# Second attention with its narrow diagonal groups spread out, and the first attention's queries and keys stored once as float32

## The chip, the cores and the metric

The program runs on one NeuronCore of a Trainium2 chip. The time is the device time of one launch in microseconds, compared by medians of several runs. PE is TensorE, ACT ScalarE, DVE VectorE, POOL GpSimd, SP the SyncE queue that issues every DMA here.

## The reference, cut to what matters

Two transformer layers on x of (4, 2048, 256), each `x + attention(xn) + ffn(xn)`. In the first layer the "attention" is a linear recurrence and the "ffn" is a mixture of attention heads (the program's first attention), in the second they are a causal attention (the program's second attention) and a gated feed-forward:

```python
# first layer: 4 of 16 heads of 64, chosen per sequence by a router, no mask
Qk = take_along_axis(Q, idx, axis=1) * g      # Kk, Vk likewise
attn = softmax(einsum('bksd,bktd->bkst', Qk, Kk) / sqrt(64))
out = einsum('bkst,bktd->bksd', attn, Vk) @ Wo + bo
# second layer: 16 heads of 16, causal
scores = einsum('bhid,bhjd->bhij', Qh, Kh) / sqrt(16)
scores = scores * causal - 1e10 * (1 - causal)
vals = einsum('bhij,bhjd->bhid', softmax(scores), Vh) @ W_o + b_o
```

## The kernel before

The program is a chain of stages, each a block in which every engine runs its own loop and waits on semaphores: `recurrence`, `route` (picks the heads), `project0` (queries, keys and values of the picked heads), `attend0` (first attention), `between` (output of layer one, projections of layer two, feed-forward), `attend1` (second attention), `close`. Loops are written by `pipelined`, which unrolls a few steps and lets an engine's body look at steps ahead or behind (`at(1)`, `at(-1)`). Intermediates go through device memory.

**Two parts of a number.** Matrix products that must keep float32 accuracy use float32r operands: a value is split into a rounded high part (a copy into a float32r tile) and a low part (value minus high part), and a product is three passes, high by high, high by low, low by high.

**`project0`** (L440 to L599) walks over 16 steps: 4 sequences (a "batch" below) of 4 blocks of 512 tokens. Per step PE makes 4 products of 128x512 for queries (o = 0, 1) and keys (o = 2, 3), and one of 128x1024 for the values. ACT adds the bias and writes the high part of each (L564), then DVE makes the low part from the same bank (L593); a bank is free when DVE is done. SP stores high and low parts and the values, 512 KB a store, five stores a step (L509, L511), from tiles of two slots: the evacuations of step t wait for the stores of step t - 2. SP also loads the next batch's weights, twelve small transfers each in the steps q = 1 and q = 2, in the queue ahead of that step's stores (L490 to L496). At a batch's start ACT rounds the new weights (L553) and DVE makes their low parts (L576).

**`attend0`** (L602 to L958) handles 8 units of two heads, 4 query blocks of 512 each. A unit is loaded by five 1 MB transfers: high and low parts of queries and keys, and the values (L704, L705), four steps ahead of its use and after the unit two before is done. In step t PE works, per key tile x of 16: three passes of scores and one row with minus the maximum (L751), two "chunks" that give row maxima of step t + 2 (L761, read by DVE at L885), and in four bursts the products with the values (L774). ACT does 32 exponentials a step (L836). The sums of the exponentials are POOL's for 12 of 16 key tiles (L862), DVE's for 4 (L899).

**`attend1`** (L1380 to L1673) handles 16 units of four heads. A unit is 40 groups, a group being one query block q (512 queries) and one key tile kt (128 keys) of all four heads: q has 4(q + 1) groups. Of these the last four cross the diagonal: kt = 4q keeps all 512 columns, the next three are narrow, 384, 256 and 128 columns (`off`). The table `GROUPS` sets their order, kt ascending:

```python
GROUPS = [(q, kt) for q in range(QB) for kt in range(S * (q + 1))]
```

In body g PE makes the last score of group g - 1, the first of g, two pairs of maximum products for the group 22 further on (`LEAD` = 44 pairs, L1518, with two mask products L1524 where the pair touches the diagonal), the middle scores of g (L1546), and the products of g - 1 with the values, accumulated over the block (L1559). Scores go through 3 banks, pairs through 2. ACT exponentiates each score (L1596), POOL zeroes what lies above the diagonal in the four diagonal groups (L1631), DVE reduces each pair to row maxima (L1649). After a block's last group ACT copies the sum out (L1606), and PE's first product of the next block waits for that. The order of the pairs has its own table, `PAIRS`.

## Time and profile before

| | |
|---|---|
| median of 3 runs | 4080.28 us (4079.29 to 4083.32) |
| the profiled execution | 4081.63 us, span 4079.80 us |
| `project0` | about 200 to 396 us of the span |
| `attend0` | about 396 to 1735 us |
| `between` | about 1735 to 2199 us |
| `attend1` | about 2199 to 3989 us |
| granted clock of PE, mean | 0.918 |

The profile gives each engine's busy time and, for the idle time in front of an instruction, what released it. PE's granted clock has two levels, 2.4 GHz (1.0 in the rows) and 1.2 GHz (0.5); a stretch in between is a mixture.

### The profile page before, as it was taken

Reading aid. Unit: us, or ns where it says so; the run is one execution under the profiler, and the core shown is the slowest. Engines: PE = TensorE matmul, PEld = TensorE weight load, DVE = VectorE, ACT = ScalarE, POOL = GpSimd, SP = SyncE. Lnnn points to the kernel's source line nnn. Section 1 sums busy time; section 2 is a strip of 40 time slices with the busy share of each in tenths; the row PEclk is TensorE's granted clock in tenths of the full one; section 3 lists DMA queues with packets and bytes.
Section 4 is the critical chain, followed back from the end, with each engine's and each line's share of the span. In section 5 each row is a group of like instructions: output and inputs, shape, how many; then the busy total and the mean of one; then the engine's idle time right before and its main releaser. Section 6 shows DMA issues by size and latency. Waiting matters only on the chain. (4 is left out here: it accounts for less than half of the span.)

```text
span 4079.8 us, 78702 instructions
## 1 busy us (share of the span) xinstructions
PE 3747.7 (92%) x24496; PEld 2060.4 (51%) x24496; DVE 2926.3 (72%) x4028; ACT 2264.2 (55%) x4267; POOL 1450.3 (36%) x1846
## 2 busy tenths in 40 slices
PE   6667699999999999789997999999999999999997
PEld 3366355555555555478884444444444444444436
DVE  7744788788878888256666878887877787878821
ACT  6733255455455554434341777776766676767761
POOL 1100377777777777633331111111111111111110
PEclk9888799999999999989997999998988999989978
DMA  4358201101101100145555233333333333322107
GB/s 135 118 182 300 71 9 58 60 7 61 60 7 61 58 9 9 44 159 199 192 194 121 35 48 48 48 48 48 48 49 47 49 48 49 48 33 44 25 6 251
DMA packets 252831, 314.65 MB, mean 77 GB/s; under 512 B 65914, under 2 KB 193018, under 8 KB 240122
## 3 DMA queue, kind: packets, MB, share of 16 engines
q1 hardware_dynamic: 252410, 309.43, 29.3%
q8 instruction: 216, 3.54, 0.4%
q14 instruction: 205, 1.68, 0.1%
HBM read 166.11 MB, written 134.22 MB: 74 GB/s over the span
## 5 line engine op out<-in xcount | busy, mean ns | idle before, releaser
L1649 DVE TENSOR_REDUCE attend_part<-attend_item_ps 128x2 f32<-128x1024 f32 (+3 forms) x1280 | 1301.7, 1060 | 335.9 <-PE attend_item_ps L1518 240.2
L1596 ACT ACTIVATE attend_probs<-attend_score_ps 128x512 f32<-128x512 f32 (+3 forms) x2560 | 1196.2, 536 | 575.9 <-PE attend_score_ps L1546 568.6
L862 POOL TENSOR_TENSOR attend_sum_p<-attend_sum_p,attend_probs 128x512 f32<-128x512 f32 x640 | 886.9, 1413 | 229.8 <-ACT attend_probs L836 223.1
L836 ACT ACTIVATE attend_probs<-attend_score_ps,attend_scale_u 128x512 f32<-128x512 f32 x1024 | 624.9, 684 | 581.4 <-PE attend_score_ps L751 575.3
L1631 POOL TENSOR_SCALAR_AFFINE_SELECT attend_probs<-attend_probs 128x128 f32<-128x128 f32 x1024 | 290.2, 292 | 1489.5 <-ACT attend_probs L1596 1472.4
L885 DVE TENSOR_REDUCE attend_part<-attend_item_ps 128x1 f32<-128x512 f32 x1024 | 657.1, 685 | 122.5 <-PE attend_item_ps L761 117.8
L774 PE MATMUL attend_pv_ps<-attend_probs,attend_v 128*64 128x512 f32 x2048 | 467.7, 598 | 0.0
L1546 PE MATMUL attend_score_ps<-attend_qs,attend_ks 49*128 49x512 f32 (+3 forms) x1280 | 397.9, 486 | 13.6 <-ACT attend_probs L1596 11.1
L1546 PE MATMUL attend_score_ps<-first_qs,first_ks 49*128 49x512 f32 (+3 forms) x1280 | 380.0, 471 | 19.9 <-issue 16.9
L1546 PEld LDWEIGHTS attend_score_ps<-attend_qs,attend_ks 49*128 49x128 f32 x1280 | 188.8, 205 | 329.4 <-ACT attend_probs L1596 283.9
L1559 PE MATMUL attend_pv_ps<-attend_probs,attend_v 128*32 128x512 f32 (+3 forms) x2560 | 336.3, 601 | 7.1 <-POOL attend_probs L1631 1.3
L1546 PEld LDWEIGHTS attend_score_ps<-first_qs,first_ks 49*128 49x128 f32 x1280 | 180.3, 198 | 312.0 <-ACT attend_probs L1596 277.6
L1559 PE MATMUL attend_pv_ps<-attend_probs,first_v 128*32 128x512 f32 (+3 forms) x2560 | 324.7, 581 | 6.4 <-ACT attend_probs L1596 1.7
L761 PE MATMUL attend_item_ps<-attend_k_hi,attend_q_hi 64*128 64x512 f32 x1024 | 263.7, 480 | 55.8 <-DVE attend_part L885 28.6
L1518 PE MATMUL attend_item_ps<-first_ks,first_qs 48*128 48x512 f32 (+3 forms) x1280 | 266.2, 441 | 36.5 <-DVE attend_part L1649 23.4
L1518 PE MATMUL attend_item_ps<-attend_ks,attend_qs 48*128 48x512 f32 (+3 forms) x1280 | 254.3, 423 | 12.1 <-DVE attend_part L1649 9.1
L774 PEld LDWEIGHTS attend_pv_ps<-attend_probs,attend_v 128*64 128x64 f32 x2048 | 135.6, 136 | 251.7 <-issue 200.7
L751 PE MATMUL attend_score_ps<-attend_q_hi,attend_k_hi 64*128 64x512 f32 x1024 | 239.2, 445 | 6.9 <-ACT attend_probs L836 3.5
L751 PE MATMUL attend_score_ps<-attend_minus,attend_unit_row 64*128 64x512 f32 x1024 | 214.0, 400 | 0.0
L751 PE MATMUL attend_score_ps<-attend_q_hi,attend_k_lo 64*128 64x512 f32 x1024 | 213.3, 398 | 0.0
L751 PE MATMUL attend_score_ps<-attend_q_lo,attend_k_hi 64*128 64x512 f32 x1024 | 213.0, 398 | 0.0
L761 PEld LDWEIGHTS attend_item_ps<-attend_k_hi,attend_q_hi 64*128 64x128 f32 x1024 | 120.8, 195 | 165.1 <-DVE attend_part L885 125.7
(211 smaller groups left out, 4794.4 us busy)
## 6 DMA issues: line engine op xcount, KB each, us to landing
qk_hi<-project_hi SPq DMA_DIRECT2D x32, 512.0 KB, 4.2
qk_lo<-project_lo SPq DMA_DIRECT2D x32, 512.0 KB, 5.3
attend_v<-v SPq DMA_DIRECT2D x16, 1024.0 KB, 19.7
parts<-between_hi SPq DMA_DIRECT2D x32, 512.0 KB, 3.4
parts<-between_lo SPq DMA_DIRECT2D x32, 512.0 KB, 4.4
v<-between_vs SPq DMA_DIRECT2D x64, 256.0 KB, 3.0
first_qs<-parts SPq DMA_DIRECT2D x48, 256.0 KB, 9.1
first_ks<-parts SPq DMA_DIRECT2D x48, 256.0 KB, 18.9
```

The source lines that it names most:

```text
L751: mm = e.matmul(score_ps[:, y % BANKS], lhs, rhs, start=(n == 0), stop=(n == 3))
L761: e.matmul(item_ps[:, slot], q_hi[rows, s.side, s.q * BLOCK + j * P:s.q * BLOCK + (j + 1) * P], k_hi[rows, s.side, kc * BLOCK:(kc + 1) * B ...
L774: mm = e.matmul(pv_ps[w * DH0:(w + 1) * DH0, :], v[:, s.side, x, w * DH0:(w + 1) * DH0], probs[:, x % RING, w], start=(x == 0), stop=(x == ...
L836: e.activation(probs[:, x % RING, w], score_ps[:, (x * W + w) % BANKS], ACT.Exp, scale=scale_u[:, s.side, w:w + 1]).then_inc(exp_done, 1)
L862: e.tensor_tensor(sum_p[:, s.slot, w], a, probs[:, x % RING, w], ALU.add).then_inc(added_p, 1)
L885: e.tensor_reduce(part[:, w, x // QB, x % QB:x % QB + 1], item_ps[:, slot], AX.X, ALU.max).then_inc(item_read, 1)
L1518: mm = e.matmul(bank[:, w, 0:width], qs[s.slot][rows, u_, tile:tile + P], ks[s.slot][rows, u_, kc * BLOCK:kc * BLOCK + width], start=True, ...
L1546: e.matmul(score_ps[:, x % BANKS, off:], ks[s.slot][rows, h // W, kt * P:(kt + 1) * P], qs[s.slot][rows, h // W, q * BLOCK + off:(q + 1) * ...
L1559: mm = e.matmul(pv_ps[h * HV:(h + 1) * HV, off:], v[s.slot][:, kt, h * HV:(h + 1) * HV], probs[:, (g * G1 + h) % RING, off:], start=(kt == ...
L1596: e.activation(probs[:, x % RING, off:], score_ps[:, x % BANKS, off:], ACT.Exp, scale=DH1 ** -0.5).then_inc(exp_done, 1)
L1631: e.affine_select(out=tile, in_=tile, compare_op=ALU.is_ge, fill=0.0, base=0, pattern=[[1, P]], channel_multiplier=-1).then_inc(masked, 1)
L1649: last = e.tensor_reduce(part[:, u_ * W:(u_ + 1) * W, j, kc], bank[:, :, 0:width], AX.X, ALU.max)
```

## The change

In `attend1` a new function orders the key tiles within a block: the three narrow groups are put between runs of full ones. Block 0 keeps 0, 1, 2, 3; block 1 becomes 0, 5, 1, 6, 2, 7, 3, 4; block 2 becomes 0, 1, 9, 2, 3, 10, 4, 5, 11, 6, 7, 8; block 3 becomes 0, 1, 2, 13, 3, 4, 5, 14, 6, 7, 8, 15, 9, 10, 11, 12. Where the code asked for kt = 0 it now asks for the block's first group. `PAIRS` stays.

In `project0` queries and keys are stored once, as float32: ACT evacuates o = 0 and 2, DVE o = 1 and 3, each with the bias, and three stores a step are left. `attend0` loads them into the tiles of the low parts (three loads of 1 MB a unit); three steps ahead of the unit's first, ACT rounds them into the tiles of the high parts, in eight pieces of 128x512, and POOL subtracts in place to leave the low parts, five pieces two steps ahead and three one step ahead. PE waits for `rounded` before the unit's first chunk and for `rest` before its first pass with a low part.

```diff
@@ project0 @@
-        STORES = 4 + 1
+        STORES = 2 + 1
...
-                    for ready, tile, view in ((hi_ready, hi, hi_v), (lo_ready, lo, lo_v)):
-                        e.wait_ge(ready, (s.t + 1) * 4)
-                        for r in range(2):
-                            e.dma_start(at_step(view, s.b)[s.q, r], tile[:, s.slot, 2 * r:2 * r + 2].bitcast(F32)).then_inc(stored[s.slot], 16)
+                    for r in range(2):
+                        e.wait_ge(even_ready, s.t * 2 + r + 1)
+                        e.wait_ge(odd_ready, s.t * 2 + r + 1)
+                        e.dma_start(at_step(qk_v, s.b)[s.q, r], qk[:, s.slot, 2 * r:2 * r + 2]).then_inc(stored[s.slot], 16)
...
-                    for o in range(4):
-                        e.wait_ge(qk_ready, s.t * 4 + o + 1)
-                        e.activation(hi[:, s.slot, o], qk_ps[:, o], ACT.Identity, bias=bias[:, o:o + 1]).then_inc(hi_ready, 1)
+                    for o in (0, 2):
+                        e.wait_ge(product_ready, s.t * 4 + o + 1)
+                        e.activation(qk[:, s.slot, o], qk_ps[:, o], ACT.Identity, bias=bias[:, o:o + 1]).then_inc(even_ready, 1)
...
-                    for o in range(4):
-                        e.wait_ge(hi_ready, s.t * 4 + o + 1)
-                        e.scalar_tensor_tensor(out=lo[:, s.slot, o], in0=qk_ps[:, o], scalar=bias[:, o:o + 1],
-                                               in1=hi[:, s.slot, o].bitcast(F32), op0=ALU.add, op1=ALU.subtract).then_inc(lo_ready, 1)
+                    for o in (1, 3):
+                        e.wait_ge(product_ready, s.t * 4 + o + 1)
+                        e.tensor_scalar(qk[:, s.slot, o], qk_ps[:, o], bias[:, o:o + 1], None, ALU.add).then_inc(odd_ready, 1)
@@ attend0 @@
-        LOADS = 5
+        LOADS = 3
+        PIECES = 2 * QB
+        PIECES_AT = {2: {2: (0, 0), 4: (0, 1), 6: (0, 2), 8: (0, 3), 10: (1, 0)}, 1: {2: (1, 1), 4: (1, 2), 6: (1, 3)}}
...
-                h, l = at_step(hi_v, s.b), at_step(lo_v, s.b)
-                for dst, src in ((q_hi, h[0]), (k_hi, h[1]), (q_lo, l[0]), (k_lo, l[1])):
-                    e.dma_start(dst[:, i].bitcast(F32), src).then_inc(unit_in[i], 16)
+                for dst, r in ((k_lo, 1), (q_lo, 0)):
+                    e.dma_start(dst[:, i].bitcast(F32), at_step(qk_v, s.b)[r]).then_inc(unit_in[i], 16)
...
+                        if n == 1 and w == 0 and x == 0 and s.q == 0:
+                            e.wait_ge(rest, (s.b + 1) * PIECES)
...
-                if x == 0 and w == 0:
-                    e.wait_ge(unit_in[s.side], (s.uses + 1) * 16 * LOADS)
+                if x == 0 and w == 0 and s.q == 0:
+                    e.wait_ge(rounded, (s.b + 1) * PIECES)
...
+                    if ahead is not None and ahead.q == 0 and x % 2 == 0:
+                        if x == 0:
+                            e.wait_ge(unit_in[ahead.side], (ahead.uses + 1) * 16 * LOADS)
+                        hi, raw = ((k_hi, k_lo), (q_hi, q_lo))[x // 2 // QB]
+                        cols = slice(x // 2 % QB * BLOCK, (x // 2 % QB + 1) * BLOCK)
+                        e.activation(hi[:, ahead.side, cols], raw[:, ahead.side, cols].bitcast(F32), ACT.Copy).then_inc(rounded, 1)
...
+                    for d, unit in parts:
+
+                        if m not in PIECES_AT[d]:
+                            continue
+                        r, n = PIECES_AT[d][m]
+                        hi, raw = ((k_hi, k_lo), (q_hi, q_lo))[r]
+                        tile = raw[:, unit.side, n * BLOCK:(n + 1) * BLOCK]
+                        e.wait_ge(rounded, unit.b * PIECES + r * QB + n + 1)
+                        e.tensor_tensor(tile, tile.bitcast(F32), hi[:, unit.side, n * BLOCK:(n + 1) * BLOCK].bitcast(F32),
+                                        ALU.subtract).then_inc(rest, 1)
@@ attend1 @@
-    GROUPS = [(q, kt) for q in range(QB) for kt in range(S * (q + 1))]
+
+
+    def order(q):
+
+        whole, part = list(range(S * q + 1)), list(range(S * q + 1, S * (q + 1)))
+        gaps = len(part) + 1
+        kts = []
+        for n in range(gaps):
+            kts += whole[n * len(whole) // gaps:(n + 1) * len(whole) // gaps] + part[n:n + 1]
+        return kts if kts[0] == 0 else [0] + [kt for kt in kts if kt != 0]
+
+    GROUPS = [(q, kt) for q in range(QB) for kt in order(q)]
...
+    FIRST = [min(g for g in range(NG) if GROUPS[g][0] == q) for q in range(QB)]
...
-                if kt == 0:
+                if g in FIRST:
                     wait(e, u_ready, s.t * QB + q)
...
-                                  probs[:, (g * G1 + h) % RING, off:], start=(kt == 0), stop=(g == LAST[q]))
+                                  probs[:, (g * G1 + h) % RING, off:], start=(g in FIRST), stop=(g == LAST[q]))
```

How the rows move, at three places. First ACT in `attend1`, over one unit's blocks 1 and 2 (`attend_probs` are the exponentials, `attend_u` is the copy after a block, the width is the group's columns). Before:

```order
L1606 ACTIVATE attend_u<-attend_pv_ps 128x512
L1596 ACTIVATE attend_probs<-attend_score_ps 128x512 x16
L1596 ACTIVATE attend_probs<-attend_score_ps 128x384 x4
L1596 ACTIVATE attend_probs<-attend_score_ps 128x256 x4
L1596 ACTIVATE attend_probs<-attend_score_ps 128x128 x4
L1596 ACTIVATE attend_probs<-attend_score_ps 128x512 x4
L1606 ACTIVATE attend_u<-attend_pv_ps 128x512
L1596 ACTIVATE attend_probs<-attend_score_ps 128x512 x32
L1596 ACTIVATE attend_probs<-attend_score_ps 128x384 x4
L1596 ACTIVATE attend_probs<-attend_score_ps 128x256 x4
L1596 ACTIVATE attend_probs<-attend_score_ps 128x128 x4
L1596 ACTIVATE attend_probs<-attend_score_ps 128x512 x4
```

Now:

```order
L1636 ACTIVATE attend_u<-attend_pv_ps 128x512
L1626 ACTIVATE attend_probs<-attend_score_ps 128x384 x4
L1626 ACTIVATE attend_probs<-attend_score_ps 128x512 x4
L1626 ACTIVATE attend_probs<-attend_score_ps 128x256 x4
L1626 ACTIVATE attend_probs<-attend_score_ps 128x512 x4
L1626 ACTIVATE attend_probs<-attend_score_ps 128x128 x4
L1626 ACTIVATE attend_probs<-attend_score_ps 128x512 x12
L1636 ACTIVATE attend_u<-attend_pv_ps 128x512
L1626 ACTIVATE attend_probs<-attend_score_ps 128x512 x4
L1626 ACTIVATE attend_probs<-attend_score_ps 128x384 x4
L1626 ACTIVATE attend_probs<-attend_score_ps 128x512 x8
L1626 ACTIVATE attend_probs<-attend_score_ps 128x256 x4
```

Both begin with the copy that ends block 0, behind block 1's first group. No two narrow groups are neighbours now, and the group in front of a block's last full run is the 128 column one.

Second, SP in `project0`, the last weight load and the stores of the steps q = 2 and 3 of the first batch, before:

```order
L496 DMA project_stage_bias_v<-in_L_ffn_bv 128x64
L509 DMA qk_hi<-project_hi 128x2x512 x2
L509 DMA qk_lo<-project_lo 128x2x512 x2
L511 DMA v<-project_vs 128x1024
L509 DMA qk_hi<-project_hi 128x2x512 x2
L509 DMA qk_lo<-project_lo 128x2x512 x2
L511 DMA v<-project_vs 128x1024
```

Now:

```order
L496 DMA project_stage_bias_v<-in_L_ffn_bv 128x64
L509 DMA qk<-project_qk 128x2x512 x2
L511 DMA v<-project_vs 128x1024
L509 DMA qk<-project_qk 128x2x512 x2
L511 DMA v<-project_vs 128x1024
```

Two stores of the five a step are gone; the order is kept.

Third, POOL in `attend0`, a step two ahead of the first one of a unit (`attend_sum_p` are the sums of exponentials, `attend_k_lo` and `attend_q_lo` the new subtractions):

```order
L870 TENSOR_TENSOR attend_sum_p<-attend_sum_p,attend_probs 128x512 x2
L879 TENSOR_TENSOR attend_k_lo<-attend_k_lo,attend_k_hi 128x512
L870 TENSOR_TENSOR attend_sum_p<-attend_sum_p,attend_probs 128x512 x4
L879 TENSOR_TENSOR attend_k_lo<-attend_k_lo,attend_k_hi 128x512
L870 TENSOR_TENSOR attend_sum_p<-attend_sum_p,attend_probs 128x512 x4
L879 TENSOR_TENSOR attend_k_lo<-attend_k_lo,attend_k_hi 128x512
L870 TENSOR_TENSOR attend_sum_p<-attend_sum_p,attend_probs 128x512 x4
L879 TENSOR_TENSOR attend_k_lo<-attend_k_lo,attend_k_hi 128x512
L870 TENSOR_TENSOR attend_sum_p<-attend_sum_p,attend_probs 128x512 x4
L879 TENSOR_TENSOR attend_q_lo<-attend_q_lo,attend_q_hi 128x512
L870 TENSOR_TENSOR attend_sum_p<-attend_sum_p,attend_probs 128x512 x2
L870 TENSOR_TENSOR attend_sum_p<-attend_probs 128x512 x2
```

Each subtraction stands behind four additions, or fewer at a step's end; before, these rows were additions alone.

## Rows read from the trace of the kernel before

**Rows 1.** The page: PE's granted clock in 40 equal slices, in tenths.
```profile
PEclk9888799999999999989997999998988999989978
```

**Rows 2.** Windows: length, busy PE, PEld, DVE, ACT, POOL; PEclk, DMA, GB/s.
```profile
500.00:1650.00 1150.00, 1139.52 (x7186) 647.15 (x7184) 923.78 (x1353) 591.22 (x971) 888.15 (x647) 0.99 0.10 35
2251.00:3863.00 1612.00, 1543.78 (x12116) 686.94 (x12113) 1280.82 (x1499) 1142.97 (x2460) 272.30 (x961) 0.92 0.30 45
```

**Rows 3.** Timeline of SP in `project0`: start, duration, instruction.
```profile
248.04 0.95 SPq L509 DMA_DIRECT2D qk_hi<-project_hi  x2
249.04 2.15 SPq L509 DMA_DIRECT2D qk_lo<-project_lo  x2
```

**Rows 4.** Timeline of PE, a batch's first product, in brackets idle before.
```profile
266.82 0.77 PE L474 MATMUL project_qk_ps<-project_x_hi,project_w_hi 128*128 128x512 f32 x1 [5.72 <-DVE project_w_lo L576]
```

**Rows 5.** Timeline of ACT in `project0`: rounding of weights, an evacuation.
```profile
223.83 1.67 ACT L553 ACTIVATE project_w_hi<-project_stage 128x512 fp32r<-128x512 f32 x3 [19.75 <-DMA project_stage_bias_v<-in_L_ffn_bv]
265.14 1.67 ACT L553 ACTIVATE project_w_hi<-project_stage 128x512 fp32r<-128x512 f32 x3 [3.79 <-DMA project_stage_bias_v<-in_L_ffn_bv]
271.62 1.88 ACT L564 ACTIVATE project_hi<-project_qk_ps,project_bias 128x512 fp32r<-128x512 f32 x3 [3.87 <-DMA v<-project_vs]
...
351.84 1.67 ACT L553 ACTIVATE project_w_hi<-project_stage 128x512 fp32r<-128x512 f32 x3 [5.61 <-DMA project_stage_bias_v<-in_L_ffn_bv]
```

**Rows 6.** Timeline at the start of `attend0`: first load issued, first product.
```profile
398.44 0.35 SPq L704 DMA_DIRECT2D attend_q_hi<-qk_hi  x1
...
414.43 0.79 PE L761 MATMUL attend_item_ps<-attend_k_hi,attend_q_hi 64*128 64x512 f32 x2 [24.54 <-DMA attend_v<-v]
```

**Rows 7.** Lines L553 and L1262: count, ns min/median/max, first, last.
```profile
L553 ACT ACTIVATE project_w_hi<-project_stage x12: 614/616/629, 223.8 to 352.9; 128x512 fp32r<-128x512 f32 x12
...
L1262 POOL TENSOR_TENSOR between_xs_lo<-between_xs,between_xs_hi x32: 1090/1263/1278, 1759.1 to 2159.4; 128x512 fp32r<-128x512 f32 x32
```

**Rows 8.** Timeline of PE in `attend1`, value products of two full groups.
```profile
2634.51 1.07 PE L1559 MATMUL attend_pv_ps<-attend_probs,attend_v 128*32 128x512 f32 x8
...
2637.11 1.06 PE L1559 MATMUL attend_pv_ps<-attend_probs,attend_v 128*32 128x512 f32 x8
```

**Rows 9.** The same, last full and next block's first, blocks 1-3.
```profile
2590.34 1.07 PE L1559 MATMUL attend_pv_ps<-attend_probs,attend_v 128*32 128x512 f32 x8
...
2599.63 0.64 PE L1559 MATMUL attend_pv_ps<-attend_probs,attend_v 128*32 128x512 f32 x4
...
3058.37 1.07 PE L1559 MATMUL attend_pv_ps<-attend_probs,attend_v 128*32 128x512 f32 x8
...
3067.13 1.06 PE L1559 MATMUL attend_pv_ps<-attend_probs,attend_v 128*32 128x512 f32 x8
...
3098.44 1.06 PE L1559 MATMUL attend_pv_ps<-attend_probs,attend_v 128*32 128x512 f32 x8
...
3108.37 1.06 PE L1559 MATMUL attend_pv_ps<-attend_probs,first_v 128*32 128x512 f32 x8
```

**Rows 10.** Windows of 14 us at three unit ends; columns as in rows 2.
```profile
3106.00:3120.00 14.00, 12.40 (x109) 5.83 (x109) 12.82 (x18) 10.25 (x26) 4.25 (x15) 1.00 0.96 123
...
3324.00:3338.00 14.00, 13.37 (x84) 6.72 (x78) 10.27 (x12) 7.45 (x19) 4.30 (x16) 0.54 0.95 118
...
3434.00:3448.00 14.00, 13.14 (x88) 6.68 (x80) 10.33 (x13) 9.04 (x23) 4.54 (x16) 0.62 0.95 121
```

**Rows 11.** Timeline of PE as in rows 8, around two unit ends.
```profile
3120.48 1.06 PE L1559 MATMUL attend_pv_ps<-attend_probs,first_v 128*32 128x512 f32 x8
...
3316.64 1.06 PE L1559 MATMUL attend_pv_ps<-attend_probs,attend_v 128*32 128x512 f32 x8
...
3340.13 1.93 PE L1559 MATMUL attend_pv_ps<-attend_probs,first_v 128*32 128x512 f32 x8
...
3343.69 1.06 PE L1559 MATMUL attend_pv_ps<-attend_probs,first_v 128*32 128x512 f32 x8
```

**Rows 12.** Timeline of PE at a unit's end, one of five such waits.
```profile
2775.49 0.41 PE L1546 MATMUL attend_score_ps<-first_qs,first_ks 49*128 49x128 f32 x1 [3.51 <-issue]
```

More of the change, by code:

```diff
@@ L437, in _, with project0 @@
             link(e.tensor_scalar(gate[:], ex[:], norm[:, 0:1], None, ALU.mult))
-def project0(nc, xnT, Wq, Wk, Wv, bq, bk, bv, chosen, qk_hi, qk_lo, v0, passed):
-    hi_v, lo_v = (a.rearrange("r (b o u) d (q n) -> b q r (u d) o n", b=B, o=2, n=BLOCK) for a in (qk_hi, qk_lo))
+def project0(nc, xnT, Wq, Wk, Wv, bq, bk, bv, chosen, qk0, v0, passed):
+    qk_v = qk0.rearrange("r (b o u) d (q n) -> b q r (u d) o n", b=B, o=2, n=BLOCK)
     v0_v = v0.rearrange("b p (q s) e -> b q p s e", s=S)
@@ L528, in body @@
                         e.wait_ge(w_lo_ready, s.b * 3 + o // 2 + 1)
-                    wait(e, lo_ready, (s.t - 1) * 4 + o + 1)
+                    wait(e, (even_ready, odd_ready)[o % 2], (s.t - 1) * 2 + o // 2 + 1)
                     for c in range(C):
@@ L576, in body @@
                         e.tensor_tensor(w_lo[:, n], stage[:, n], w_hi[:, n].bitcast(F32), ALU.subtract).then_inc(w_lo_ready, 1)
-                    wait(e, hi_ready, cur.t * 4)
-                    wait(e, lo_ready, cur.t * 4)
+                    wait(e, even_ready, cur.t * 2)
+                    wait(e, odd_ready, cur.t * 2)
                     e.tensor_copy(bias[:], stage_bias[:]).then_inc(bias_ready, 1)
@@ L599, in _, with attend0 @@
             pipelined(e, NBLK, 4, body)
-def attend0(nc, qk_hi, qk_lo, v0, gates, o0, ident, passed):
+def attend0(nc, qk0, v0, gates, o0, ident, passed):
     W = 2
@@ L613, in attend0 @@
     RING, BANKS, SLOTS = 8, 4, 3
-    hi_v, lo_v = (a.rearrange("r (u w) d n -> u r (w d) n", w=W) for a in (qk_hi, qk_lo))
+    qk_v = qk0.rearrange("r (u w) d n -> u r (w d) n", w=W)
     v0_v = v0.rearrange("b p t (k e) -> b k p t e", k=K0 // W)
@@ L686, in attend0 @@
         gates_in, consts, scaled, staged = sem("gates_in"), sem("consts"), sem("scaled"), sem("staged")
-        unit_in = sem("unit_in", 2)
+        unit_in, rounded, rest = sem("unit_in", 2), sem("rounded"), sem("rest")
         item_ready, item_read = sem("item_ready"), sem("item_read")
@@ L823, in body @@
             def body(at):
-                cur, prev = at(0), at(-1)
+                ahead, cur, prev = at(3), at(0), at(-1)
                 if cur is not None and cur.q == 0:
@@ L842, in body @@
                         e.activation(u[:], pv_ps[:], ACT.Copy).then_inc(u_ready, 1)
-            pipelined(e, n_blocks, 2 * QB, body, ahead=0, behind=1)
+            pipelined(e, n_blocks, 2 * QB, body, ahead=3, behind=1)
         @block.gpsimd
@@ L849, in body @@
                 s = at(0)
-                if s is None:
-                    return
+                parts = [(d, at(d)) for d in (2, 1) if at(d) is not None and at(d).q == 0]
                 for m in range(1, len(by_pool)):
-                    x = by_pool[m]
-                    for w in range(W):
-                        e.wait_ge(exp_done, s.t * N + x * W + w + 1)
-                        if m == 1:
-                            wait(e, summed, (s.t - 2) * W + w + 1)
-                            a = probs[:, by_pool[0] % RING, w]
-                        else:
-                            e.wait_ge(added_p, s.t * NP + (m - 2) * W + w + 1)
-                            a = sum_p[:, s.slot, w]
-                        e.tensor_tensor(sum_p[:, s.slot, w], a, probs[:, x % RING, w], ALU.add).then_inc(added_p, 1)
-            pipelined(e, n_blocks, 2 * QB, body, ahead=0, behind=1)
+                    if s is not None:
+                        x = by_pool[m]
+                        for w in range(W):
+                            e.wait_ge(exp_done, s.t * N + x * W + w + 1)
+                            if m == 1:
+                                wait(e, summed, (s.t - 2) * W + w + 1)
+                                a = probs[:, by_pool[0] % RING, w]
+                            else:
+                                e.wait_ge(added_p, s.t * NP + (m - 2) * W + w + 1)
+                                a = sum_p[:, s.slot, w]
+                            e.tensor_tensor(sum_p[:, s.slot, w], a, probs[:, x % RING, w], ALU.add).then_inc(added_p, 1)
+                    for d, unit in parts:
[7 more added lines that the diff above has]
+                                        ALU.subtract).then_inc(rest, 1)
+            pipelined(e, n_blocks, 2 * QB, body, ahead=2, behind=1)
         @block.vector
@@ L1541, in score @@
                 x = g * G1 + h
-                if kt == 0 and h == 0:
+                if g in FIRST and h == 0:
                     e.wait_ge(row_in[q % 2], (s.t * 2 + q // 2 + 1) * 16 * G1)
@@ L1801, in program @@
             route(nc, means, Wr0, br0, chosen, gates)
-            project0(nc, xnT, Wq0, Wk0, Wv0, bq0, bk0, bv0, chosen, qk_hi, qk_lo, v0, passed)
-        attend0(nc, qk_hi, qk_lo, v0, gates, o0, ident[:], passed)
+            project0(nc, xnT, Wq0, Wk0, Wv0, bq0, bk0, bv0, chosen, qk0, v0, passed)
+        attend0(nc, qk0, v0, gates, o0, ident[:], passed)
         with ExitStack() as inner:
```

8 lines of the change are left out of this document (4 added, 4 removed).

## The prediction

> **What bounds the kernel now.** I read three views: the page with its forty slices, the windows by stage, and the timelines of the engines where a stage waits. In the page's slices the granted clock of PE is under its full tenths in most of the second half [rows 1]. So a busy PE is not a fast PE here. The windows split it: in the middle of the first attention PE is busy 1139.5 of 1150 us at clock 0.99, so that stage is bound by PE's own work and nothing smaller can shorten it; in the second attention PE is busy 1543.8 of 1612 us, but at 0.92 [rows 2]. 0.92 is a mixture of the two levels, 2.4 and 1.2 GHz. The timelines then give the change three places: the projection in front of the first attention (SP and its stores), the start of the first attention, and the order of the groups in the second.
>
> **Projection of queries and keys.** SP issues everything: in the second step of a batch it first issues the next batch's weights, then the stores of that step. The stores take 0.95 us of queue time for the high parts and 2.15 for the low parts [rows 3]; that of the values follows. The change keeps two stores of raw float32 (0.95), drops the two of the low parts (2.15), and moves 1.5 MB a step where 2.5 MB moved. Per batch SP stands on the path once: PE has finished the old batch and sits idle 5.72 us until the rounded new weights are there [rows 4], and the weights wait for SP. The rounding of weights begins at 223.83, 265.14 and, two batches on, 351.84 [rows 5]: three periods in 128.0 us, the first 41.3, the other two 43.35 on average. In the first period SP's chain in front of the last weight load loses one set of low stores, 2.15 us. I take another 1.0 off for weight loads that no longer queue behind backed-up stores: my choice, between 0 and the 3.6 that are left of PE's 5.72. That makes 38.2. The two later periods are longer by 2.0; in each batch's first step ACT's evacuations stand still for a store of two steps before, 3.87 us in the one shown [rows 5]. With 60% of the bytes I expect that wait to go, so 38.2 as well. Saved: 128.0 - 3 x 38.2 = 13.4. The last batch has no weights to wait for; a stall inside it and the queue's tail behind it give about 2 more, by the same wait. Sum of this stage: -15.4 us, bounds -6 (three times the 2.15 alone) and -22. ACT and DVE each get two evacuations where ACT had four and DVE four; they were not what PE waited for, so this gives nothing.
>
> **Start of the first attention.** Loads are issued from 398.44 and the first product runs at 414.43, 16.0 us later, behind 5 MB [rows 6]. Now 3 MB must land: 16.0 x 3/5 = 9.6 if it goes by bytes alone. Then ACT rounds eight pieces at 0.616 us [rows 7], 4.9 us, which is new on this path. 9.6 + 4.9 = 14.5, and with some fixed latency in the landing about 15.5: -0.5 us, bounds -1.5 and +3.
>
> **Inside the first attention.** For each of the seven later units ACT gets 8 x 0.616 = 4.9 us and POOL 8 subtractions, which I price at 1.263 as that of the later stage on the same shape [rows 7], 10.1 us. What hides them: in 1150 us ACT is busy 591 and POOL 888 [rows 2], so both have idle time, 262 us on POOL against 7 x 10.1 = 71. The roundings stand between exponentials of a step three ahead of their first use, the subtractions one or two steps ahead. Nothing waits on them but PE, once per unit, long after. Cost 0. If the cover were gone, the bound is each rounding delaying an exponential that PE waits for: 7 x 4.9 = 34 us; I keep +6 for the range, because PE's bank waits come only after two whole key tiles.
>
> **Second attention, the groups.** One group is four heads by one key tile: four scores on PE, four exponentials on ACT, then the products with the values. Starts of those products tell the pace: 2634.51 to 2637.11, 2.60 us for a full group [rows 8]. This is a loop (values of one group, last score and exponential of the next), not a full engine. Each narrow group shortens it twice, by its own values and by its own exponential, wherever it stands; to first order the order of groups is worth nothing. But PE also works off two row maximum products per group, for a block half a unit ahead, and DVE must read them. Compare the stretch from the last full group over the three narrow ones to the next block's first: 9.29 us in block 1, 8.76 in block 2, 9.93 in block 3 at the full clock [rows 9]. Block 2 reads narrow products there, the others mostly wide ones. So in blocks 1 and 3 three narrow groups in a row outrun DVE's reading, by 0.53 and 1.17 us. With each narrow group between full ones the spare time of the neighbours takes that up: 1.70 per unit, of which I count 1.5, x 16 units = **-24 us** (bounds 0 and -27). Block 0 keeps its order.
>
> **Second attention, the clock.** Block 3's three narrow groups are followed by block 0's full one and three narrow ones: seven of eight groups light. I laid a 14 us window over that place at each of the 15 unit ends. The clock is 1.00 in the one at 3106, 0.95 in another, and low in 13; the row at 3324 stands for eight at 0.53 to 0.58, the row at 3434 for five at 0.50 to 0.76 [rows 10]. The price: from block 3's last full group to the second group of block 1 it is 3098.44 to 3120.48, 22.04 us, where the clock holds, and 3316.64 to 3343.69, 27.05 us, where it falls [rows 9, 11]. 5.0 us per fall. At those five PE first stands some 3.5 us waiting for its own instructions [rows 12]; that stays, and so does their fall. In the new order four full groups stand ahead of block 0, and block 1 alternates. Three narrow groups in a row remain in block 0. I expect two thirds of the eight falls' price back: 8 x 5.0 x 2/3 = **-27 us**. Bounds: 0 and -40.
> Here the trace and a rule of the Trainium skill part. In "TensorE: Matmul & The Clock Gate", section "HAM oscillation — how this bites in real kernels", the clock falls because matmul bursts are parted by waits in which PE is idle. By that rule an order without such waits has nothing to win, and this term would be 0. At the eight ends PE is busy 13.37 of 14 us, so the trace bears the rule out only at the five.
>
> **Sum.** -15.4 - 0.5 + 0 - 24 - 27 = -67 on the profiled execution's 4081.63 (its span is 4079.80, the rest lies around it). The median of the runs is 4080.28, 1.35 less, so: 4080.3 - 67 = 4013.
>
> **The rivals.** *The clock stays down* (0.25): the falls are set off by block 0's own narrow run, which is not changed. For it: that run has the lightest groups; the clock held in only two of fifteen ends. Against: two ends did hold with the same block 0 and a worse block 3. Time: 4080.3 - 15.4 - 0.5 - 24 = 4040. The rule above leads here too.
> *The order is neutral* (0.12): the loop's additivity is all there is, DVE's reading moves with the groups, the clock falls as before. Only the projection gains: 4064. Against it speaks the difference between blocks 2 and 3.
> *The clock recovers later* (0.10), the one that ends slower: today it comes back in block 1's first two full groups, 3340.13 being slow and 3343.69 fast. If it needs two heavy groups together, then in the new block 1 (0, 5, 1, 6, 2, 7, 3, 4) it comes back six groups later, at about 1.0 us each (a slow full group there takes 3.56, a fast one 2.60): 10 ends x 6 = +60. With -40 from projection and reading: 4100. It decides for slower from seven such ends on.
> *The change doesn't do what it says*: both parts are visible in the order of instructions, so this has no chance of its own.
>
> **How the numbers follow.** The forecast has 0.53, the rivals 0.25, 0.12 and 0.10. About 0.2% (8 us) is what a measurement tells from no change. Faster by more than that: forecast and the first two rivals, less 0.02 for small mixtures, 0.88. Slower: 0.09. Within: 0.03. The range for 8 in 10 runs from 3990 (projection -20, reading -27, clock -40) to 4066, which takes in the first two rivals; the slow one is left out.
>
> **What would show it.** Projection: rounding of weights every 38 us where it was 41 to 43, the idle row of 5.72 near 2.5. Start: first product 15 to 16 us after its first load. First attention: PE still 99% busy at 0.99. Second: 8.8 us per narrow stretch summed over the block wherever the groups stand, a unit of 99 to 100 us where it was 105 without an instruction stall, and windows at the unit ends at 0.9 or more in five or more of the ten undisturbed ends. I am wrong if the unit keeps its length, if the clock is low in block 1, or if SP still releases the weights after 41 us.

## The result and the profile after

The changed kernel takes 4093.72 us (median of 8 runs, 4083.68 to 4115.73), the one before 4080.86 in runs beside it (8 runs, 4068.48 to 4093.03). The ratio is 1.0033, 95% interval 1.0017 to 1.005: slower by 13 us, where 67 us faster was forecast. The profiled execution of after took 4083.68 us, the shortest of the eight, with a span of 4081.7; so it shows less of the loss than the median has.

The page of after first: in the second half its slices show the granted clock of PE higher than in [rows 1] in three places and lower in one, the others are alike.

```profile
PEclk9888799999999999899996999999989999989988
```

The windows over the two attentions, the same stretches as [rows 2]: in the second, PE's clock went from 0.92 to 0.94 and its busy time from 1543.8 to 1496.1 us, and still it was not done sooner. PE was idle for 116 us there, where it had been for 68.

```profile
500.00:1650.00 1150.00, 1134.32 (x7163) 645.29 (x7161) 933.82 (x1342) 613.25 (x1017) 953.30 (x701) 0.99 0.08 24
2251.00:3863.00 1612.00, 1496.07 (x11954) 677.78 (x11950) 1253.26 (x1478) 1134.36 (x2424) 269.12 (x938) 0.94 0.29 44
```

Projection and start, in the timelines of ACT, PE and SP. The rounding of weights now comes every 37.7, 39.3 and 39.7 us [rows 5 had 41.3, 43.35, 43.35], PE's idle time before a batch is 2.15 us [rows 4: 5.72], and the first product stands 15.45 us behind the first load [rows 6: 16.0].

```profile
224.72 1.67 ACT L553 ACTIVATE project_w_hi<-project_stage 128x512 fp32r<-128x512 f32 x3 [19.85 <-DMA project_stage_bias_v<-in_L_ffn_bv]
...
341.41 1.67 ACT L553 ACTIVATE project_w_hi<-project_stage 128x512 fp32r<-128x512 f32 x3 [4.83 <-DMA project_stage_bias_v<-in_L_ffn_bv]
```
```profile
264.51 0.47 PE L474 MATMUL project_qk_ps<-project_x_hi,project_w_hi 128*128 128x512 f32 x1 [2.15 <-DVE project_w_lo L576]
...
400.22 0.80 PE L763 MATMUL attend_item_ps<-attend_k_hi,attend_q_hi 64*128 64x512 f32 x2 [21.75 <-ACT attend_q_hi L835]
```
```profile
384.77 0.35 SPq L704 DMA_DIRECT2D attend_k_lo<-qk  x1
```

From such starts the account of the two profiled executions (after minus before, us): at the first attention's first product -14.2 us; through that stage +4.3; between the attentions -1.9, so -11.8 at the second one's first value products; over its first 15 units **+23.4**; over the last unit -11.6, 3.5 of it in block 0 as at the other unit ends, the rest where its clock happened to stay high for longer; at the end +1.9.

The 15 units by block, worked out from the starts of the value products (mean us of 15, then the shortest of each). The first score of block 2 is issued ahead of block 1's last value products, so a wait for block 2's row counts in block 1 here:

```
           block 0        block 1         block 2         block 3         unit
before     11.94 (9.50)   21.83 (19.90)   30.28 (29.62)   43.39 (41.24)   107.4
after       9.63 (9.42)   25.38 (20.25)   30.50 (29.91)   43.49 (41.50)   109.0
```

Block 0 gained 2.3 us: the fall of the clock at the unit's end is gone. How long these 15 units stood at the low clock, added up by block from the granted clock in the traces (us), shows where the falls went instead:

```
           block 0   block 1   block 2   block 3
before      130.0      55.7      24.7      46.1
after         5.3     125.7      22.3      43.0
```

The same 14 us window as in [rows 10], laid over the 15 unit ends of after, gives 1.00 nine times and 0.87 to 0.95 in the other six; two of the fifteen:

```profile
3104.80:3118.80 14.00, 12.51 (x118) 5.86 (x110) 12.66 (x18) 9.82 (x25) 5.13 (x18) 1.00 0.93 115
3215.30:3229.30 14.00, 12.99 (x114) 6.48 (x110) 11.43 (x16) 9.50 (x24) 4.88 (x18) 0.92 0.96 119
```

Blocks 1 and 2 lost 3.8, nearly all of it in block 1. What stands there is shown by PE's timeline in one unit: a score that waits for its row of maxima, and in two others value products that wait for nothing the profile shows (the record of the weight loads says "issue"; the matmul's own is put down to ACT in the first of them).

```profile
2366.84 0.50 PE L1576 MATMUL attend_score_ps<-attend_qs,attend_ks 49*128 49x512 f32 x1
2371.10 0.79 PE L1576 MATMUL attend_score_ps<-attend_qs,attend_ks 49*128 49x512 f32 x1 [3.77 <-DMA attend_qs<-attend_row]
...
2684.37 0.15 PEld L1589 LDWEIGHTS attend_pv_ps<-attend_probs,first_v 128*32 128x32 f32 x7 [1.66 <-issue]
...
3343.87 0.20 PEld L1589 LDWEIGHTS attend_pv_ps<-attend_probs,first_v 128*32 128x32 f32 x7 [2.21 <-issue]
```

And SP's queue in front of the first of them: all 4 MB of the next unit, then the row, 2 KB a head.

```profile
2339.78 2.69 SPq L1391 DMA_DIRECT2D first_qs<-parts  x6
2342.51 2.75 SPq L1391 DMA_DIRECT2D first_ks<-parts  x6
2345.31 0.42 SPq L1392 DMA_DIRECT2D first_v<-v  x1
2347.24 2.43 SPq L1521 DMA_DIRECT2D attend_qs<-attend_row  x4
```

The row is issued at 2347.24 and lets PE go at 2371.10, 23.9 us later. Right behind that wait the clock is low, and so it is right behind the stall at 3343.87:

```profile
2371.00:2385.00 14.00, 13.90 (x63) 6.02 (x63) 7.51 (x7) 7.12 (x14) 1.17 (x4) 0.51 0.01 3
...
3344.00:3357.00 13.00, 13.00 (x70) 6.06 (x68) 6.45 (x7) 5.95 (x14) 2.00 (x7) 0.50 0.74 147
```

PE's waits over the 15 units, summed by the profile (us, times, longest), of before:

```profile
PE attend_score_ps L1546 <- issue: 16.9, 5, 3.5
PE attend_item_ps L1518 <- issue: 5.3, 5, 2.8
PE attend_score_ps L1546 <- DMA attend_qs<-attend_row: 2.3, 2, 2.2
```

and of after:

```profile
PE attend_score_ps L1576 <- issue: 14.7, 6, 2.8
PE attend_score_ps L1576 <- DMA attend_qs<-attend_row: 12.1, 6, 3.8
PE attend_pv_ps L1589 <- issue: 6.8, 5, 2.2
PE attend_score_ps L1576 <- DMA first_qs<-attend_row: 1.6, 2, 1.0
```

So the first score of block 2 waits for its row in eight units, 13.7 us in all. In block 1 come stalls without a releaser, and they are more than the 6.8 us above: with the five that the matmul's record puts down to ACT, and one in front of a score, they stand in eleven units and make 17.6 us. Of the 14 falls of the clock that begin in block 1, eleven begin at such a stall or at the wait for the row (within 1.6 us of its end); in before five falls begin there. Before had one wait for the row and one stall of any size (the others are under 0.9 us), and each stood in a unit at whose start the clock had held:

```profile
2382.07 0.50 PE L1546 MATMUL attend_score_ps<-attend_qs,attend_ks 49*128 49x512 f32 x1 [2.15 <-DMA attend_qs<-attend_row]
...
3127.62 1.01 PE L1518 MATMUL attend_item_ps<-first_ks,first_qs 48*128 48x512 f32 x3 [2.81 <-issue]
```

**Theory A.** The new order keeps the clock up at the unit's end. Block 0 is then 3.4 us shorter, and blocks 1 and 2 run into the load of the next unit, which starts with the unit: the row of block 2 lies behind it in the DMA rings, and PE's own instructions seem to. The waits, and the low clock behind most of them, cost more than the fall did. **Theory B** (the third rival): alternating narrow and full groups bring the clock down in block 1 by themselves. **Theory C**: the storage part disturbs the second attention.

### The profile page after: what moved, and what is told of

Same layout as the page of the kernel before. It is cut to its first block and busy times, and to the rows that moved or that the text cites. A ratio compares the mean times of both kernels' runs of the same rounds, so it can differ in the third digit from the quotient of the medians.

```text
span 4081.7 us, 78686 instructions
## 1 busy us (share of the span) xinstructions
PE 3706.0 (91%) x24496; PEld 2054.2 (50%) x24496; DVE 2913.6 (71%) x3996; ACT 2282.2 (56%) x4299; POOL 1530.6 (37%) x1910
## 5 line engine op out<-in xcount | busy, mean ns | idle before, releaser
L1576 PE MATMUL attend_score_ps<-attend_qs,attend_ks 49*128 49x512 f32 (+3 forms) x1280 | 389.0, 470 | 24.6 <-DMA attend_qs<-attend_row 12.1
L1548 PE MATMUL attend_item_ps<-first_ks,first_qs 48*128 48x512 f32 (+3 forms) x1280 | 271.8, 432 | 45.7 <-DVE attend_part L1679 37.7
```

The lines of the kernel that those rows point to most:

```text
L1548: mm = e.matmul(bank[:, w, 0:width], qs[s.slot][rows, u_, tile:tile + P], ks[s.slot][rows, u_, kc * BLOCK:kc * BLOCK + width], start=True, ...
L1576: e.matmul(score_ps[:, x % BANKS, off:], ks[s.slot][rows, h // W, kt * P:(kt + 1) * P], qs[s.slot][rows, h // W, q * BLOCK + off:(q + 1) * ...
```

## The experiments

Times are medians; the runs of before beside the three sets had medians of 4080.51, 4079.94 and 4084.40.

**Parts alone.** e1: `attend1` as before, the rest as changed. e2: the reverse.

> The storage part of the change alone, second attention in its old order. From the two traces: first output store of the first attention 14.7 us earlier, of which that stage gives back 4.9. If the parts add, this is 10 to 12 us faster than before: about 4070 (4066 to 4074). If the storage part is also what disturbs the second attention (a different phase of loads against instructions), it is slower than that: 4080 or more.

> The new order of groups alone, with the old storage. If the parts add, it is the change less the storage part: 20 to 27 us slower than before, about 4104 (4098 to 4112), with the waits of PE on the row (attend_qs<-attend_row) seen in the change at the head of block 2 in at least five units. If the order is harmless and the storage part does the damage: 4075 to 4085.

e1: 4068.46, ratio 0.9965 (0.995 to 0.998). e2: 4107.62, ratio 1.0062 (1.0043 to 1.0081). They add up: -12 and +27 make +15, and the change is +13. Theory C falls. In e2 the row is waited for eight times, 14.0 us, and row maximum products stand 21.5 us behind nothing that the profile shows.

**The load behind the row.** e3, from the changed kernel:

```
-                wait(e, pv_done, (s.t - 1) * NG)
+                e.wait_ge(pv_done, (s.t - 1) * NG + 5)
...
-                if at(1) is not None and not (isinstance(at(1).t, int) and at(1).t == 0):
-                    load(at(1))
                 for g in range(NG):
+                    if g == 5 and at(1) is not None and not (isinstance(at(1).t, int) and at(1).t == 0):
+                        load(at(1))
```

> The changed kernel, with the load of the next unit (4 MB) issued after five groups of the unit instead of at its start, so behind the row of block 2 in the queue. Theory A (PE waits at the head of block 2 for a row that lands 24 us after its issue because it is queued behind the load, and these waits and the late instructions beside them put the clock down in blocks 1 and 2): the row waits (13.7 us in eight units) are gone, and with them part of the falls; 15 to 35 us faster than the change, 4060 to 4078. Theory B (alternating narrow and full groups in block 1 put the clock down by themselves): the low stretches in block 1 stay, time within 5 us of the change, 4088 to 4098, at best less the 13.7.

e3: 4038.14, ratio 0.9895 (0.9876 to 0.9913): 56 us less than the change, where theory A had 15 to 35. By the semaphore updates in the traces the row of block 2 lands 24.1 us behind its issue in after (mean of 14 units), and 3.5 us in every one of them in e3 and e4. Of e3's waits the stalls at the five unit ends are left, a sixth of 1.8 us, and a small new one, as the load now ends close to its first use:

```profile
PE attend_score_ps L1576 <- issue: 14.6, 6, 2.8
PE attend_item_ps L1548 <- DMA first_v<-v: 2.7, 3, 1.7
```

**The load in pieces.** e4, from the changed kernel; `load` and `load_unit` take a piece (0 to 11 the 256 KB ones, 12 the values):

```
+        PLACES = {4: [12], 12: [7, 8], 13: [9, 10], 14: [11], **{5 + n: [n] for n in range(7)}}
...
+                e.wait_ge(pv_done, (s.t - 1) * NG + g)
...
+                    if g in PLACES and at(1) is not None and not (isinstance(at(1).t, int) and at(1).t == 0):
+                        for piece in PLACES[g]:
+                            load(at(1), piece, g)
```

> The changed kernel, with the load of the next unit issued in pieces of 256 KB, one or two per group over groups 4 to 14 (the values' 1 MB first). Theory A: the row waits are gone as above, and PE's instructions no longer queue behind 4 MB, so the stalls 'issue' in block 1 (1.2 to 2.2 us in eight units) shrink below 0.5 us: 25 to 45 us faster than the change, 4050 to 4068. Theory B: the clock is low in block 1 as before, 4080 to 4098.

e4: 4023.78, ratio 0.9855 (0.9834 to 0.9875): 70 us less than the change, where 25 to 45 were expected. Its waits and its second attention, same stretch as [rows 2], now at 0.97:

```profile
PE attend_score_ps L1580 <- issue: 13.1, 5, 2.9
PE attend_item_ps L1552 <- DMA attend_ks<-parts: 0.9, 3, 0.5
```
```profile
2251.00:3863.00 1612.00, 1515.62 (x12440) 685.36 (x12436) 1304.50 (x1536) 1179.39 (x2535) 283.84 (x989) 0.97 0.26 46
```

Block means are 9.83, 21.18, 30.30 and 43.28: block 1 gained 4.2 us with its alternation unchanged, and six falls begin in it instead of 14 (6 in e3, too). That speaks against B as the cause of the loss; the six have no wait above 0.65 us in front of them, and e1, with the old order, has none, so a small part may be the alternation's. That the stalls "issue" of block 1 are gone when the load stands elsewhere shows that they hang on it; that they are PE's instructions being fetched is inferred, no row names it. e3 and e4 take away the wait for the row and these stalls together, so what each of the two costs alone stays open.

**Block 1 in its old order.** e9, with the load where the change has it:

```
-    GROUPS = [(q, kt) for q in range(QB) for kt in order(q)]
+    GROUPS = [(q, kt) for q in range(QB) for kt in (order(q) if q >= 2 else range(S * (q + 1)))]
```

> The changed kernel (load at the unit's start) with the groups of block 1 in their old ascending order, blocks 2 and 3 spread as in the change. Theory A (late row and late instructions behind the load): the unit ends stay free of falls, block 0 at 9.5 us, so block 2 still comes before its row; row waits in at least five units and a time within 10 us of the change, 4084 to 4104. Theory B (the alternation in block 1 brings the clock down, the third rival of the prediction): block 1 goes back to 19.8 to 20.7 in nearly all units and block 2 to 29.9, 4040 to 4060.

e9: 4103.72, ratio 1.005 (1.0033 to 1.0067), no better than the change. The row is waited for in 14 of 15 units, 43.4 us, and again 14 falls begin in block 1, now without any alternation there. B falls.

```profile
PE attend_score_ps L1576 <- DMA first_qs<-attend_row: 22.9, 7, 3.9
PE attend_score_ps L1576 <- DMA attend_qs<-attend_row: 20.5, 7, 4.9
```

**The same collision made in the kernel before.** e10, the old order and storage:

```
     e.dma_start(v[:], at_step(v1, t)).then_inc(arrived, 16)
+    e.dma_start(MORE[0][t % 2 if isinstance(t, int) else 0], at_step(v1, t)).then_inc(arrived, 16)
```

> The kernel before, with 1 MB more to move at the start of each unit (the values are loaded a second time, into DRAM that nobody reads), so the row of block 2 lands behind 5 MB instead of 4. Theory A: the row lands some 5 us later, 28 to 29 us after its issue, and block 2 comes 26.4 us after it: a wait of 2 us or more on the row in most units even in the old order, with stalls for instructions in block 1; 4110 to 4170. If the load is hidden there as my prediction took for granted: 4075 to 4088.

e10: 4124.47, ratio 1.0094 (1.0076 to 1.0111). Waits for the row in 13 units, 34.5 us. The row landed less late than I wrote (issued at 2363.64, PE released at 2388.74: 25.1 us, not 28; in the mean of 14 units 24.7, and 21.3 in before), but the slack of the old order was smaller than I took it, too.

```profile
PE attend_score_ps L1550 <- DMA attend_qs<-attend_row: 24.0, 7, 5.1
PE attend_score_ps L1550 <- issue: 16.6, 5, 3.6
PE attend_item_ps L1522 <- issue: 14.8, 5, 4.1
PE attend_score_ps L1550 <- DMA first_qs<-attend_row: 10.5, 6, 3.6
```

**Is the order worth anything?** e5 is e1 with the spread load of e4.

> Storage part and spread load as in the run before, but the groups in their old ascending order. Theory A says that the load hurt only where block 0 ran at the full clock; in the old order the clock is low at every unit end (17 us low, the price 3.4 us in block 0), so the spread load wins little here: 4060 to 4068 against 4068.5 for the storage part alone, and the falls at all unit ends stay. If instead the new order is neutral and the load did everything, it is as fast as the run with the new order and the spread load: 4018 to 4030.

e5: 4049.27, ratio 0.9924 (0.9903 to 0.9945). The order is worth 25 us once the load is out of the way. The time missed the 4060 to 4068 that theory A gave, and so did "the falls at all unit ends stay": e5 is 19 us faster than e1, and in its profiled run block 0 is below 12 us in six of units 1 to 14, in e1's in one. Why a load later in the unit helps there stays open.

**What paces a group.** e6 is e4 with `bank[:, :, 0:width // 2]` in DVE's read, so the maximum is taken over half of each product's columns.

> New order and spread load; DVE reads only the first half of the columns of each row maximum product in the second attention (the maximum is taken over half the keys). My prediction took full groups to be paced by the loop of values, scores and exponentials (2.60 us) with DVE free enough to catch up beside them. If so, the full group stays at 2.60 and the time within 10 us of 4024. If DVE's reading (two of 1.06 to 1.18 us per group) paces the full groups too, the full group falls to 2.4 or less and the time by over 60 us, below 3965.

e6: 3934.36, ratio 0.964 (0.962 to 0.9659): 89 us less than e4. The full group stays at 2.60, as the first reading of the pace has it, and the time falls below 3965, as the second has it: what shrinks is the narrow groups. With each block at its shortest a unit goes from 101.0 to 96.8 us, 67 us over 16 units; the rest of the 89 lies in the clock and in the stages before. Each group of one unit with the time from its value products to the next group's, worked out from their starts:

```
e4 block 1  0:2.47 5:2.57 1:2.42 6:2.32 2:2.15 7:2.82 3:2.63 4:2.76
e6 block 1  0:2.46 5:2.28 1:2.31 6:2.00 2:2.15 7:2.02 3:2.63 4:2.76
e4 block 3  0:2.60 1:2.55 2:2.47 13:2.55 3:2.62 4:2.49 5:2.66 14:2.17 6:2.61 7:2.44 8:2.15 15:2.71 9:2.60 10:2.60 11:3.49 12:2.93
e6 block 3  0:2.61 1:2.55 2:2.47 13:2.39 3:2.61 4:2.49 5:2.31 14:2.18 6:2.61 7:2.43 8:2.14 15:2.02 9:2.60 10:2.61 11:3.49 12:2.93
```

So DVE's reading does hold back narrow groups, and still does when they stand between full ones. DVE reads twice per group, and two wide products one behind the other take it 2.36 of a full group's 2.60 us, here in before:

```profile
2638.88 2.36 DVE L1649 TENSOR_REDUCE attend_part<-attend_item_ps 128x2 f32<-128x1024 f32 x2 [0.24 <-PE attend_item_ps L1518]
```

The neighbours have a quarter of a microsecond to lend. `item_ps` has two banks, with PE waiting for the read of the product two before, so a lag can't be carried over more than one group; this last point is argued from the code, not tried.

**The end of a block.** In after, the last two groups of a unit take 3.49 + 2.92 us where two full ones take 5.20: the next unit's first score waits 0.69 us for a last exponential of 512 columns. e8 is e4 with `gaps = len(part)`, so each block ends narrow.

> New order and spread load, but each block ends with its last narrow group instead of the full one on the diagonal (0 5 1 2 6 3 4 7; 0 1 2 9 3 4 5 10 6 7 8 11; 0 1 2 3 13 4 5 6 7 14 8 9 10 11 12 15). The first score of a unit waits for the last exponential of the unit before (0.69 to 0.78 us where that is 512 wide, 0.37 to 0.46 where 128), and the copy of a block waits for its last values. If the ends of blocks cost what this difference says, 0.3 to 0.7 us per unit end and as much at blocks 1 and 2: 10 to 30 us faster than 4024, 3995 to 4014. If the clock falls again at the unit ends because a narrow group now stands next to block 0: 17 us low at most ends and 4030 to 4070.

e8: 4025.81 (3997.03 to 4029.68), ratio 0.9861 (0.984 to 0.9881): no gain at the median, which lies between the two times that I had given. The profiled execution is the shortest of the five, 3997.03. In it blocks 1 to 3 are shorter (shortest 19.85, 29.47, 41.14; in e4 20.14, 29.95, 41.51), and block 0 is at 10.27 in the mean (9.83), so a part of each half of the expectation came true.

**The last unit.** In e4 its first 47 us run at the full clock, blocks 0 and 1 in 9.53 and 20.25 us. From 3858 on, where PE has no row maximum products left to do, the clock is low to its end, here over part of block 3:

```profile
3883.50:3933.00 49.50, 45.35 (x166) 13.64 (x170) 0.75 (x3) 25.08 (x53) 4.61 (x16) 0.50 0.01 3
```

e11 is e4 with work that nobody reads, from group 19 of the last unit on, called twice in each group that carries no turned output or row, behind a wait for DVE's last read of these banks:

```
+            def fill(s, half):
+                for n in range(2):
+                    for w in (1, 0):
+                        rows = slice(w * HALF, w * HALF + R)
+                        e.matmul(item_ps[:, half, w, 0:2 * P], qs[s.slot][rows, 0, 3 * BLOCK:3 * BLOCK + P],
+                                 ks[s.slot][rows, 0, 0:2 * P], start=True, stop=True)
```

> New order, spread load, and in the last unit, from its group 19 on, PE runs row maximum products that nobody reads (eight of 256 columns per group, as many columns as the real ones that are missing there). If the clock is low in that stretch because PE has too little to do (last unit low from 3858 to 3954, block 3 in 56.3 us against 41.6 in the other units), more work makes it shorter: block 3 in 42 to 47 us, 4010 to 4015. If it is low for another reason (waits between products), the stretch stays at 56 us or gets longer: 4024 to 4028.

e11: **3996.63**, ratio 0.9785 (0.9764 to 0.9806), the fastest that leaves nothing of the computation out. Block 3 of that unit took 36.97 us for 56.34, below the 42 to 47 that I had expected, and block 2 29.22 for 35.36. That the clock was low for want of work fits this; but the added products also fill the waits between the real ones, and the run doesn't tell the two apart.

```profile
3856.00:3896.00 40.00, 37.46 (x304) 17.34 (x305) 0.75 (x3) 29.21 (x62) 4.60 (x16) 0.96 0.02 5
```

e12 adds the same to e8.

> The order in which every block ends with its narrow group (e8), spread load, and the filled last unit. In e8 the profiled run was 3997 and the others up to 4030. If these differ by the clock in the last unit (which held in the profiled one: block 3 in 41.4 us), all runs now come out near it: 3990 to 4005. If they differ elsewhere, 4000 to 4020.

e12: 4007.69, ratio 0.9803 (0.9779 to 0.9827), above what I expected if only the last unit differed (3990 to 4005). Block 0 takes 12.5 to 13.0 us in the first four units and 11.50 in the mean: with a narrow group next to block 0 falls at the unit ends are back. The change's order, with full groups there, keeps block 0 at 9.42 to 10.11 us in all fifteen units of after; in e4 it takes 12.47 in the first unit and at most 10.20 in the others.

**The first attention.** e7 is e4 with `tile[:, 0:P // 2]` and its partner in POOL's subtraction: 64 of 512 columns.

> New order and spread load; POOL's subtractions for the low parts in the first attention cover 64 of 512 columns each, the rest of the low parts is left unsubtracted. If POOL's 64 subtractions are what costs the first attention 4.9 us (late sums, late reading of the turned output by DVE, PE waiting for its bank), first to last store of that stage goes back from 1193.6 to about 1189 and the time to about 4019. If it is ACT's roundings, nothing changes: 1193 to 1194.

e7: 4018.45, ratio 0.9847 (0.983 to 0.9864), 5 us under e4 and inside the scatter of both. The time is the one expected (4019), but not for the reason given: the stage itself didn't get shorter, first to last store took 1197.9 us, not 1189 (1196.7 in e4). It can't be read so simply, as the stage has short falls of the clock, 8 in after, 10 in before and in e4, 16 in e7, and its length goes with them. With ten falls each it takes 1298.7 us from its first product to its last row of products in before and 1306.0 in e4: the storage part costs it some 7 us, by one execution of each. PE's waits for its bank put down to DVE's turned output (8 times, 2.9 us in after) are gone in e7. So POOL's subtractions are a part of it; how large a part stays open.

## Why the prediction was wrong

- **Projection, -15.4.** Right in mechanism, near in size: three periods in 116.7 us, -11.3 for -13.4 forecast, idle time 2.15 for 2.5. With the **start of the first attention** (15.45 us for 15.5) the first attention's first product came 14.2 us sooner, forecast 15.9.
- **Inside the first attention, 0.** Missed: +4.3 in the profiled run, some 7 at an equal number of falls. The cover I named (idle time on ACT and POOL) was an average over the stage. Eight waits of PE behind DVE's turned output, 2.9 us, hang on POOL's subtractions, as they are gone in e7; where the rest stands no run shows.
- **Reading, -24.** Failed. Its step was "the spare time of the neighbours takes that up". With each block at its shortest a unit takes 100.3 us before and 101.1 after, so the spread order costs 0.8 us a unit where it was to give 1.5. That DVE's reading holds narrow groups back is borne out in the new order (e6); how much of the 0.53 and 1.17 us of [rows 9] was reading no run tests. But a full group has 0.24 us to spare, and the last two groups of a unit now take 1.2 us more than two full ones.
- **Clock at the unit ends, -27.** The falls at the unit ends went, and more of them than the two thirds I gave: also those behind PE's own stall, which I had said would stay. Block 0 alone gained 2.3 us a unit, 35 us over the 15. But blocks 1 and 2 lost 3.8 us a unit, 57 us.
- **The step that failed the sum** is in that same term: I took the price of a fall back in full and did not ask what blocks 1 and 2 wait for when they come 3.4 us sooner, while the next unit's load is still landing. The row of block 2 needs 23.9 us behind the load, issued in group 3, and is waited for 13.7 us in all; stalls without a releaser in block 1 add 17.6; and with them the low clock moved into block 1 (125.7 us there, 55.7 before). Without the load in that place both are gone and the kernel takes 4023.78 (e4). [Rows 11] showed 22.04 us with the clock held, and 7 us further in the same unit stood a stall of 2.81.
- **The rival "the clock recovers later"** had the right sign, and that its 4100 was near is luck; its mechanism was another. Eleven of 14 falls in block 1 follow a wait or a stall, and e9 takes the alternation away without gain.
- **The rule set against this term.** At the eight ends where PE has no stall of its own the clock was 0.53 to 0.58 before and is 0.90 to 1.00 now; at the five with one (3.2 to 3.5 us before, 2.3 to 2.8 now) it was 0.50 to 0.76 and is 0.87 to 0.95. e1 keeps the falls (0.50 to 0.62 at 14 of 15 ends), so the order did it, with PE busy less, not more. In block 1 it is otherwise: 0.51 right behind a wait of 3.77 us, and e4 without these waits stands at 0.97 over the stage. The Trainium skill, "TensorE: Matmul & The Clock Gate", section "HAM oscillation — how this bites in real kernels", has the clock fall because bursts of matmuls are parted by waits: the trace agrees for eleven of the 14 falls in block 1, and at the unit ends the order of light and heavy groups decided.

## What to carry to other kernels

When a change makes one stretch shorter, list every transfer that was issued before it and is needed after it, with its landing time behind what lies in the same rings, and subtract. A bulk load issued at the start of a step belongs behind the small transfer that the step itself needs, and in pieces: here both together were worth 19 us in the old order (e5 against e1) and 70 in the new (e4 against the change), 56 of them by the later place alone (e3). Where work is held back by an engine that is 90% busy in the full case (2.36 of 2.60 us here), spreading it bought nothing; read the spare time in the full case first.

## What was unexpected of the hardware

- An 8 KB row (four DMAs) takes 23.9 us to land behind 4 MB, and 3.5 us with the load issued after it (e3, e4). The Trainium skill, "DMA: Bandwidth & Descriptors", section "Queues, rings and completion order", has each DMA engine consume descriptors in the order of its ring; the trace agrees.
- PE stalls without a releaser in block 1 come and go with a load that SP issues: 17.6 us in eleven units of after, none in e4.
- Added work made a stretch shorter: block 3 of the last unit took 56.34 us, with PE busy 45.35 of 49.5 us at clock 0.50, and 36.97 us with more products, at 0.96.
